# All four quarters of the next weights issued and cast at the head of each FFN round

### Which function is being tuned?

```python
expert_inputs = jax.vmap(lambda h, i: h[i])(hidden_states, token_indices)
gate = jax.nn.silu(jnp.einsum('becd,edf->becf', expert_inputs, w1))
value = jnp.einsum('becd,edf->becf', expert_inputs, w2)
expert_out = jnp.einsum('becf,efd->becd', gate * value, w3)
weighted = expert_out * expert_weights[..., None]
# weighted rows are added back at their tokens
```

### Which lines change?

The four quarters of the next round are issued at the head of a round, each with its casts behind it, instead of one quarter at the head, one behind the SiLU, one behind the product and one behind the output matmuls.

```diff
             emit_casts()
             if nxt is not None:
-                issue_quarter(nxt[0], nxt[1], 0, npar)
+                for qq in range(4):
+                    issue_quarter(nxt[0], nxt[1], qq, npar)
+                    emit_casts()
             p.need("t", wcast[par][1])
...
             for f in range(4):
                 sil.append(p.prod("s", lambda s, f=f: s.activation(
                     s_gs[:, f * 256:(f + 1) * 256], fb[f][:, 0:256], AF.Silu)))
-            emit_casts()
-            if nxt is not None:
-                issue_quarter(nxt[0], nxt[1], 1, npar)
             p.need("t", *sil)
...
             thb = p.prod("v", lambda v: v.tensor_mul(s_hb[:], s_gs[:], s_vs[:]))
             gs_free = thb
             gv_free = thb
-            emit_casts()
-            if nxt is not None:
-                issue_quarter(nxt[0], nxt[1], 2, npar)
             p.need("t", thb)
...
             w_cons[par][3] = tym
             hb_used = tym
-            emit_casts()
-            if nxt is not None:
-                issue_quarter(nxt[0], nxt[1], 3, npar)
```

### What does the profiler show before the change?

How to read it: one execution, slowest core, us unless ns; L and a number is a source line. 1 busy time by engine, 2 the same in 40 slices (tenths; PEclk the granted TensorE clock), 3 DMA queues, 4 the chain that set the end, 5 groups by cost and what they waited for, 6 DMA issues and landing times.

```text
span 6372.0 us, 53002 instructions; the slowest of 8 cores (6292.0 to 6372.0 us)
## 1 busy us (share of the span) xinstructions
PE 2818.2 (44%) x16633; PEld 1759.3 (28%) x16857; DVE 2009.7 (32%) x5175; ACT 871.9 (14%) x1731; POOL 153.0 (2%) x278
## 2 busy tenths in 40 slices
PE   0006353535353535663300155555555555555555
PEld 0003232323232323341100133333433333343222
DVE  1103131222222222323318433333333333333434
ACT  0003232323232323350000000000000000000000
POOL 0000000000000000000000000000000000000000
PEclk9977676767676767776655587777778787778888
DMA  1220101010101010003210166666556666654101
GB/s 46 57 61 8 46 10 46 10 43 14 43 14 42 15 42 15 12 6 119 80 21 0 56 192 188 183 184 189 159 168 195 174 196 193 181 162 122 40 27 37
DMA packets 387412, 541.05 MB, mean 85 GB/s; under 512 B 184100, under 2 KB 200774, under 8 KB 387142
## 3 DMA queue, kind: packets, MB, share of 16 engines
q1 hardware_dynamic: 263590, 235.36, 12.6%
q10 hardware_dynamic: 84992, 167.79, 9.1%
q0 software_dynamic: 38560, 134.51, 6.9%
HBM read 474.67 MB, written 29.36 MB: 79 GB/s over the span
## 4 chain that ended last, share of the span: by engine, by line
PE 30%; DMA 27%; DVE 17%; SPq 15%; issue 6%; ACT 2%; DVEq 2%; ACTq 0%; POOLq 0%
DMA s_wf<-w 19%; SPq L85 15%; PE pO L521 8%; PE pS L1172 4%; DMA s_otT<-s_otil 3%; PE pO L978 2%; DVE s_w3c L950 2%; DVEq L74 2%; PE pQ L404 2%; DVE s_m L803 1%; PE pQ L528 1%; PE pA L404 1%; DVE s_ohs L1160 1%; PE pA L528 1%; PE pQ L978 1%
## 5 line engine op out<-in xcount | busy, mean ns | idle before, releaser
L521 PE MATMUL pO<-s_v,s_et 128*128 128x257 bf16 x4096 | 640.5, 290 | 430.9 <-ACT s_et L512 397.7
L521 PEld LDWEIGHTS pO<-s_v,s_et 128*128 128x128 bf16 x4096 | 421.0, 103 | 624.3 <-issue 490.3
L404 PE MATMUL pQ<-s_xnT,s_wqT 128*128 128x512 bf16 x248 | 75.9, 474 | 1099.6 <-DVE s_qt L412 728.3
L1033 PE MATMUL pQ<-s_xgT,s_w1c 128*128 128x256 bf16 x1024 | 224.2, 410 | 420.3 <-DVE s_w1c L950 420.3
L1087 PE MATMUL pO<-s_w3c,s_hb 128*128 128x512 bf16 x960 | 298.7, 480 | 219.3 <-DVE s_hb L1073 219.3
L512 ACT ACTIVATE s_et<-pQ,s_bias 128x512 bf16<-128x512 f32 x512 | 337.2, 690 | 79.6 <-PE pQ L498 42.8
L404 PEld LDWEIGHTS pQ<-s_xnT,s_wqT 128*128 128x128 bf16 x256 | 29.2, 116 | 1145.1 <-issue 1129.8
L512 ACT ACTIVATE s_et<-pA,s_bias 128x512 bf16<-128x512 f32 x512 | 338.6, 692 | 16.8 <-PE pA L528 12.7
L1045 ACT ACTIVATE s_gs<-pQ 128x256 bf16<-128x256 f32 x128 | 42.1, 381 | 2097.4 <-PE pA L1033 2044.0
L978 PE MATMUL pQ<-s_ohg,s_x2n 128*128 128x256 bf16 x512 | 110.3, 302 | 468.6 <-DVE s_ohg L965 468.6
L1172 PE MATMUL pS<-s_ye,s_ohs 128*128 128x512 bf16 x994 | 257.9, 401 | 121.1 <-DVE s_ohs L1160 110.1
(11 more groups left out here) (198 smaller groups left out, 4002.1 us busy)
## 6 DMA issues: line engine op xcount, KB each, us to landing
s_wf<-w ACTq DMA_DIRECT2D x256, 512.0 KB, 5.7
s_wf<-w SPq DMA_DIRECT2D x256, 512.0 KB, 5.3
s_wf<-w POOLq DMA_DIRECT2D x256, 512.0 KB, 5.4
s_xstage<-x SPq DMA_DIRECT2D x16, 512.0 KB, 3.7
s_wsf<-wq ACTq DMA_DIRECT2D x16, 512.0 KB, 4.3
s_wsf<-wk ACTq DMA_DIRECT2D x16, 512.0 KB, 3.8
s_wsf<-wv ACTq DMA_DIRECT2D x16, 512.0 KB, 3.7
s_wsf<-wo ACTq DMA_DIRECT2D x16, 512.0 KB, 3.8
```

What stands on the lines that cost most here:

```text
L404: ins = t.matmul(bank[:], wbuf[:, j * 256 + et * 128: j * 256 + et * 128 + 128], s_xnT[:, j * T + qc * 512: j * T + (qc + 1) * 512], start ...
L521: return t.matmul(pO[qt][:, 0:257], s_et[:, kt * 512 + qt * 128: kt * 512 + qt * 128 + 128], s_v[:, kt * 257:(kt + 1) * 257], start=(kt == ...
L1033: g_ins = t.matmul(fb[f][:, 0:256], s_w1c[par][:, j * 512 + f * 128: j * 512 + f * 128 + 128], s_xgT[:, j * 256:(j + 1) * 256], start=(j = ...
```

### How fast was the old version?

| | |
|---|---|
| time, median of 3 runs | 6456.73 us |
| lowest, highest | 6373.57, 6567.08 us |
| profiled execution: its time, span | 6373.57, 6372.0 us |
| PE, DVE, ACT, POOL busy | 44%, 32%, 14%, 2% |
| 3700 to 5540 us of the profile: PE, DVE busy | 1004.19, 662.47 us of 1840 |
| the same stretch: granted clock, DMA share, GB/s | 0.79, 0.61, 182 |
| `s_wf<-w` from issue to landing, median by queue | 5.3 to 5.7 us |
| share of the chain that ended last: landings of `s_wf<-w` | 19% |

### What was predicted before the run?

The transfer and cast chain was taken as the bound; 7.4 us at an expert's end plus 3.1 us for w3 casts gave 10.5 us, 168 us for 16 experts, 145 us net with shorter landings: 6600 us, range 6470 to 6700.

### Did it help?

New time over old: 1.0358, so slower.

The changed kernel took 6650.56 us (median of 12 runs), the kernel before 6466.14 us (median of 12, three of them those above). Of runs in the same state of the chip, the ratio is 1.0358, with a 95% interval from 1.0287 to 1.0429: slower, by some 230 us (3.58% of about 6.4 ms). The profiled execution has a span of 6599.8 us against 6372.0.

The account below looks back on a forecast made before the run.

Parts of the forecast that it names:

- The transfer and cast chain sets the pace: In this stage's weight stream, each quarter goes through issue, landing and cast, 7.06 us each, 768 quarter tiles a core.
- The end of an expert is exposed: Before s_ye, evictions and product (2.2 us), hand-over and output matmuls (about 5.2 us) now follow the 15th cycle: 7.4 us.
- The first w3 cast of a round waits for the output matmuls: That cast's buffer is read by those matmuls: 8.1 us instead of 7.06, three times an expert, 3.1 us.
- Transfers thinned by the waits land sooner: Across the stage, slightly shorter landings were expected, taking the slowdown from 168 us to 145 us net.
- The way to a better time: If contention alone slows landings, 15 cycles give back 9.9 us an expert, time about 6465 us; within 2%: 0.43.
- SiLU behind the w2 issues costs nothing: On ScalarE's queue SiLU waits behind the w2 issues, but evictions wait longer anyway; no time was added for it.

### Why was the prediction right in direction, and which terms were off?

The changed kernel is slower because of the place of the evictions in VectorE's order. The change put all four quarters' casts ahead of them, so the product, and with it the output matmuls, come only after the last landing, and VectorE then waits for those matmuls in two places: ahead of the next round's first w3 cast, and ahead of `s_ye`, the weighted output of an expert. Undoing that alone, with the fourth quarter behind the product and everything else as changed, took the ratio to the kernel before from 1.0358 to 1.0036 and an expert from 153.7 to 138.8 us (138.3 before). Taken away one at a time, the wait of the w3 cast (by a third w3 buffer) was worth 8.5 us an expert and the exposed end of an expert (fourth quarter behind the product in the fourth round alone) 7.8 us: together 16.3 against a slowdown of 15.4. Measured against the kernel before, the slowdown is 5.6 us in the 15 intervals between w3 casts of an expert, 8.2 us at its end, 1.2 us ahead of its first w3 cast, and 0.4 us elsewhere.

- **The transfer and cast chain sets the pace, about 7.06 us a quarter.** Right. It was 7.00 us before over all cores, and 7.01 us in the changed kernel wherever nothing else stood in the way. No work was added: the casts are 256 of each kind at 693 ns as before.
- **The end of an expert is exposed, 7.4 us.** Right in mechanism, a little low: from the last w3 cast to `s_ye` 8.8 us instead of 0.6, so 8.2 us. Evictions and product took the 2.2 us foreseen; from the product's end to `s_ye` it was 5.8 us instead of 5.2, for the output matmuls ran slower: over all cores they ended 5.64 us behind the product, 5.03 us before.
- **The first w3 cast of a round waits for the output matmuls, 8.1 us instead of 7.06, three times, 3.1 us an expert.** Right in mechanism, but this term was the furthest off in proportion: 3.1 us foreseen, 5.5 measured. The interval was 8.84 us: 0.84 from the last w3 cast to the evictions, 2.20 to the product's end, and 5.80 until the next w3 cast, where 0.7, 2.2 and 5.2 had been set. In the kernel before the intervals were 7.0 us, so the loss was 1.8 us each time. To take the wait away was worth more, 2.5 us each time and 7.5 us an expert, since with the third buffer these intervals were 6.33 us: the wait also hides a small gain of the new order, which the prediction did not have.
- **Transfers thinned by the waits land sooner, so 145 us instead of 168.** Wrong. Landings took 5.5 to 6.2 us (medians by queue) against 5.3 to 5.7, while the rate between 3700 and 5540 us fell from 182 to 162 GB/s on the slowest core; the 12 of 15 intervals that hold no such wait stayed at 7.0 us. A likely reason, not tested by itself: while VectorE waits ahead of a w3 cast, the w3 staging tile is full, and no w3 transfer is under way that could land sooner.
- **The way to a better time: with two matrices running ahead a quarter takes 6.4 us.** Not in the changed kernel, where it took 7.0 us. With the fourth quarter behind the product it took 6.8 us, a third of the gain named. No row gives the figure of 6.4 us.
- **Left out:** the first w3 cast of an expert came 1.2 us later; with the quarters of the fourth round in their old places it came at its old time again. In GpSimd's queue the w3 request now stands behind the small transfer of the gate row, which waited 44.93 us for the gather in the stretch read.
- **SiLU behind the w2 issues costs nothing.** Right: in 16 experts the evictions waited 18 us in all for the value matmuls (mean of the cores), 82 us before. With SiLU moved ahead of the later issues the kernel took 1.0709 of the time before, but that edit held the w2 requests back and so is no test of late SiLU alone.

So 10.5 us an expert had been foreseen and 15.4 came, 246 us in place of 168, and of 145 after the credit for sooner landings, which did not come. That the 6600 us forecast lie near the 6650.56 us measured is in part luck: the slowdown was put at 145 us and is some 230 us. The Trainium skill, in "TensorE: Matmul & The Clock Gate", section "Architectural detail: the array is 16× 32×32, not 1× 128×128", has VectorE and ScalarE as strict first-in first-out queues, and this case agrees: with the quarters of the fourth round in their old places, landed tiles stood behind the evictions for 8.01 us in the stretch read, and in the changed kernel the evictions started 3.2 us after the value matmuls had ended (mean of all cores; 0.8 us before), behind casts.

### What carries over to other kernels?

Where one engine both casts incoming tiles and evicts results, count what stands between two results in its order. Put a result that feeds another engine one tile ahead of the last cast, so that this tile's landing covers what the result starts. With all casts first, whatever waits for that other engine waits in full.

When you price a wait, build the new interval from all its pieces, and expect the work inside it to take longer if its engine stood idle before: here 5.8 us in place of 5.2, four times an expert. Before you move one engine's work, look at what else stands in that engine's queue, requests for transfers above all. And when an experiment misses, look in its trace for a stall that the edit itself made, before you give up the theory: two of the edits here had one.

### What did the runs show of the hardware that was not expected?

TensorE paid for its long idle times a second time, in clock, in both kernels; the change moved the place. Before, it stood idle ahead of the gate matmuls, and these took 410 ns each (mean of those into `pQ`) and the value matmuls 274. In the changed kernel it waits about 10 us for SiLU ahead of the value matmuls; the gate matmuls took 305 ns and the value matmuls 409, and a group of 16 of the latter took 3.57 us where it had taken 1.91. The windows of core 1 of the changed kernel show the granted clock (columns: stretch, its us, busy us and count of PE, PEld, DVE, ACT, POOL, then PEclk, DMA share, GB/s; PEld is TensorE's loading of weights):

```profile
4253.00:4262.00 9.00, 0.00 (x0) 0.00 (x0) 3.33 (x6) 1.21 (x4) 0.53 (x1) 0.72 0.76 265
4262.20:4265.40 3.20, 3.20 (x16) 2.21 (x17) 0.00 (x0) 0.00 (x0) 0.53 (x1) 0.50 0.92 184
...
4302.00:4305.00 3.00, 3.00 (x8) 1.03 (x9) 0.41 (x1) 0.00 (x0) 0.00 (x0) 0.53 0.91 239
4305.00:4306.90 1.90, 1.90 (x11) 0.87 (x9) 0.69 (x1) 0.00 (x0) 0.00 (x0) 1.00 0.77 279
```

No matmul ran for 9 us, and the value matmuls behind that ran at 0.50, the level of 1.2 GHz; the output matmuls read here began at 0.53 and reached 1.00, or 2.4 GHz, in their later part. "TensorE: Matmul & The Clock Gate" in the Trainium skill, section "What's actually happening", has half rate as the state after idleness and full rate as that after sustained work; the trace agrees.

The output matmuls show it as a series. The table has means over 14 experts, four rounds and 8 cores of one profiled execution each. The longer the idle time, the later the matmuls end; that the clock makes the difference was read in stretches like the one above, and not tested apart.

| kernel | TensorE idle ahead of the output matmuls, us | from the product's end to their end, us |
|---|---|---|
| before | 3.2 | 5.03 |
| fourth quarter behind the product | 3.7 | 5.22 |
| third w3 buffer | 4.0 | 5.37 |
| changed | 5.6 | 5.64 |
| fourth quarter behind the product in the fourth round alone | 6.0 | 5.67 |
| SiLU ahead of the later w2 requests | 19.3 | 5.90 |

Only what something waits for costs time. The slow value matmuls cost nothing here, as the evictions behind them stood behind casts anyway. The slow output matmuls cost 0.6 us in each round, which is the 5.8 us from product to `s_ye` against the 5.2 foreseen.
